# Two graph-attention layers over 128 graphs: once-only weight work placed as steps of the pipeline, other load order at the start, and unread products of ones on TensorE

## The chip, the cores and the metric

The kernel runs on one core of one Trainium2 chip. The metric is the device time of one execution in microseconds. Before the change it is 2122.53 us, the median of three runs (2121.38 to 2122.87).

## The reference

128 independent graphs of 128 nodes with 256 features, 8 heads of 32, all in float32. Two layers follow each other; both use the same adjacency as a mask.

```python
# layer 0
q, k, v = x @ Wq + bq, x @ Wk + bk, x @ Wv + bv
attn = softmax(where(adj == 0, -inf, q k^T / sqrt(32)))      # per graph and head
y = (attn @ v) @ Wo + bo + x
x = layernorm(y) * gamma + beta
# layer 1
nx = layernorm(x) * ln1_g + ln1_b
q, k, v = nx @ wq + bq, nx @ wk + bk, nx @ wv + bv
attn = softmax(q k^T / sqrt(32) + where(adj > 0, 0.1 * adj * adj, -inf))
x1 = x + (attn @ v) @ wo + bo
n2 = layernorm(x1) * ln2_g + ln2_b
out = x1 + gelu(n2 @ w1 + b1) @ w2 + b2
```

## The kernel before

Four graphs form a group; 32 groups pass through a software pipeline in which one body works on layer 0 of group i (X), layer 1 of group i-1 and i-2 (Y), and the MLP of group i-2 and i-3. Each engine has its own order of steps in the body, and the bodies -1 to 4 and the last ones are unrolled, with a loop between. The products go through eight PSUM banks; the list JOBS says, in TensorE's order, which bank each product uses and how many groups behind it is. Each weight is split once into a rounded high part and a low part for three-term products; the scales and shifts of the layer norms of layer 1 are folded into weights and biases by once-only products on TensorE (`shift_products`, `second_products`). Before the change this once-only work hangs on steps of group 0: the two sets of products before and after `scores(X, 0, 0)`, `second_weights` and `third_weights` on VectorE before and after the first `mask_scores`. In VectorE's order `mask0(0)`, which waits for the first adjacency, stands before `x_lo(0)`, on which the first projections wait; the first adjacency is issued behind all weights.

Of the kernel before, what the change touches and what calls it, by code (L numbers as in the profile page):

```python
# [17 lines left out]
G = 4  # L18
# [15 lines left out]

JOBS = [
# [26 lines left out]

def uses_before(i, pos):

    same = [q for q in range(len(JOBS)) if BANK[q] == BANK[pos]]

    def count(it):
        n = sum(exists(k - BEHIND[q]) for k in range(FIRST, it) for q in same)
        return n + sum(exists(it - BEHIND[q]) for q in same if q < pos)
    if isinstance(i, int):  # L70
        return count(i)
    return i * len(same) + (count(FIRST_FULL) - FIRST_FULL * len(same))
# [12 lines left out]
def program(nc, x, xT, adj, w):  # L85
    ctx = ExitStack()
    with ctx:
# [6 lines left out]
        def sem(name):  # L94
# [20 lines left out]
        ones = sb("ones", [P, P])  # L115
        power = sb("power", [P, G])
# [18 lines left out]
        pt = sb("pt", [P, G, H, N])  # L135
# [12 lines left out]
        cols_loaded, rows_loaded, wo_loaded, mlp_loaded = (  # L148
            sem("cols_loaded"), sem("rows_loaded"), sem("wo_loaded"), sem("mlp_loaded"))
# [5 lines left out]
        hi_made, hi_copied, lo_made = sem("hi_made"), sem("hi_copied"), sem("lo_made")  # L155
        bias_mm, bias_step, bias_act = sem("bias_mm"), sem("bias_step"), sem("bias_act")
# [24 lines left out]
        carried = sem("carried")  # L181

# [41 lines left out]

        def flat(t):
            return t[:, :, :].rearrange("p a b -> p (a b)")

        probs = [t[:, 0:2, :, :].rearrange("p a h n -> p (a h n)") for t in (pm, pt)]
        raw_qkv = [t[:, 0:6 * D].rearrange("p (c n) -> p c n", c=C) for t in probs]
        raw_o = [r1[:, 0:2, :], r1[:, 2:4, :]]  # L230
        raw_1 = [flat(x1), flat(v[1])]
        raw_2 = [y0[:, 0:2, :], y0[:, 2:4, :]] + [t[:, 6 * D:8 * D].rearrange("p (c n) -> p c n", n=D)
                                                  for t in probs]
        quarters = [slice(k * FC // 4, (k + 1) * FC // 4) for k in range(4)]
# [6 lines left out]
        def _(sp):  # L241
# [8 lines left out]
            def load_qkv(l):  # L250
                for n, part in enumerate(("q", "k", "v")):
                    sp.dma_start(raw_qkv[l][:, :, n * D:(n + 1) * D],  # L252
                                 w[f"w{part}{l}"].rearrange("(c p) n -> p c n", p=P)).then_inc(qkv_loaded[l], 16)

            def load_first():

                load_qkv(0)
                sp.dma_start(par[:, :], w["columns"]).then_inc(cols_loaded, 16)

            def load_rest():  # L260
                for l in (0, 1):
                    sp.dma_start(raw_o[l], w[f"wo{l}"].rearrange("(c p) n -> p c n", p=P)).then_inc(wo_loaded, 16)
                for dst, name in ((bo[0], "bo0"), (gamma, "gamma"), (beta, "beta"), (bo[1], "bo1"), (b2, "b2")):
                    sp.dma_start(dst[:, :], row(name)).then_inc(rows_loaded, 16)
                load_qkv(1)
                for c in range(C):
                    sp.dma_start(raw_1[c], w["w1"][c * P:(c + 1) * P, :]).then_inc(mlp_loaded, 16)
                for raw, part in zip(raw_2, quarters):
                    sp.dma_start(raw, w["w2"].rearrange("(c p) n -> p c n", p=P)[:, part, :]).then_inc(mlp_loaded, 16)

            def load_xT(b):
                if exists(b):
# [17 lines left out]
            def load_adj1(b):  # L290
                if exists(b):
# [5 lines left out]
            def load_adj0(b):  # L297
                if exists(b):
                    if exists(b - 1):
# [3 lines left out]
                      .then_inc(adj0_loaded, 16)  # L303

# [8 lines left out]
        def _(pe):  # L313
# [4 lines left out]
            def first_weights():  # L318
                pe.wait_ge(lo_made, 2 * C)

            bias = ps[6]

            def shift_products():
                pe.wait_ge(bias_step, 2)
                pe.wait_ge(wo_loaded, 32)
                for c in range(C):
                    mm(bias[:, D:2 * D], m1[:, c, :], raw_o[0][:, c, :], start=(c == 0), stop=(c == C - 1))
                pe.wait_ge(qkv_loaded[1], 48)
                for n in range(3 * C):
                    for c in range(C):  # L330
                        last = mm(bias[:, n:n + 1], raw_qkv[1][:, c, n * P:(n + 1) * P],
                                  cols[:, LB, c:c + 1], start=(c == 0), stop=(c == C - 1))
                last.then_inc(bias_mm, 1)
                pe.wait_ge(ident_done, 3)

            def second_products():
                pe.wait_ge(mlp_loaded, 96)
                pe.wait_ge(bias_step, 5)
                for m in range(FC):
                    for c in range(C):  # L340
                        mm(bias[:, m:m + 1], raw_1[c][:, m * P:(m + 1) * P],  # L341
                           lnp[:, 1, c:c + 1], start=(c == 0), stop=(c == C - 1))
                for c in range(C):
                    last = mm(bias[:, D:2 * D], m1[:, C + c, :], raw_o[1][:, c, :], start=(c == 0), stop=(c == C - 1))
                last.then_inc(bias_mm, 1)
# [8 lines left out]

            def scores(l, b, half):
                if exists(b):
                    at_start = isinstance(b, int) and l == 0 and b == 0
                    if at_start and half == 0:
                        shift_products()
                    if at_start and half == 1:  # L360
                        pe.wait_ge(bias_step, 7)
# [14 lines left out]
                    if at_start and half == 0:  # L376
                        second_products()

            def flip(l, b, g, c):
                if exists(b):  # L380
                    pe.wait_ge(norm_done[l], 2 * slot(b, g) + c + 1)
# [5 lines left out]
            def values(l, b, half):  # L387
                if exists(b):
                    out = open_job(b, f"V{l}", half)
                    for g in (2 * half, 2 * half + 1):  # L390
                        v_read = [(f"QKV{l}", 5)] if g == 0 else []
                        taken_all(pe, b, [(f"V{l}", half)], v_read + [(f"F{l}", 2 * g), (f"F{l}", 2 * g + 1)])
                        for h in range(H):
                            j, at = h % HC, (h // HC) * 2 * N + g % 2 * N
                            last = mm(out[j * HD:(j + 1) * HD, at:at + N],  # L395
                                      v[l][:, g, h * HD:(h + 1) * HD], pt[:, g, place(h), :], start=True, stop=True)
# [20 lines left out]
            def out_proj(l, b, j):  # L417
                if exists(b):
                    if l == 0 and j == 0 and isinstance(b, int) and b == 0:
                        pe.wait_ge(lo_made, 2 * C + 2)  # L420
# [7 lines left out]
            def qkv(l, b, n):  # L428
                if exists(b):
                    if n == 0 and l == 0:  # L430
# [5 lines left out]
                    if l == 1 and n == 0 and isinstance(b, int) and b == 0:  # L436
                        pe.wait_ge(lo_made, 4 * C + 2)
# [10 lines left out]
            def mlp_up(b, m):  # L448
                if exists(b):
                    if m == 0:  # L450
                        if isinstance(b, int):
                            pe.wait_ge(lo_made, 5 * C + 6)
                        taken(pe, b, "T2", C - 1)
# [5 lines left out]
            def mlp_down(b, g):  # L459
                if exists(b):  # L460
                    if g == 0:
                        taken(pe, b, "MLP1", FC - 1)
# [129 lines left out]
        def _(dve):  # L592
# [320 lines left out]
```

## Time and profile before

| what | value |
|---|---|
| time, median of 3 | 2122.53 us (2121.38 to 2122.87) |
| profiled execution | 2122.7 us, span 2120.9 us |
| TensorE matmul busy | 2050.4 us, 97% |
| TensorE weight load busy | 1834.9 us, 87% |
| ScalarE busy | 1654.9 us, 78% |
| VectorE busy | 1604.8 us, 76% |
| GpSimd busy | 996.2 us, 47% |
| chain that ended last | TensorE 94%, VectorE 2%, ScalarE 2% |
| mean granted TensorE clock | 0.989 |

The busy shares are averages over three stages: the filling of the pipeline, the steady loop, and the drain. "The chain that ended last" is followed back from the last instruction, at each step to what released it. Engines: PE is TensorE, DVE VectorE, ACT ScalarE, POOL GpSimd, SPq the queue that issues the transfers.

### The profile page before, as it was taken

The numbers are of one execution on the slowest core, as the hardware profiler recorded it, in microseconds if no ns is written. First come the engines' busy times: TensorE is split into PE (matmuls) and PEld (weight loads), VectorE is DVE, ScalarE is ACT, GpSimd is POOL, SyncE is SP. The second block draws the span as 40 slices with busy tenths as digits, with TensorE's granted clock in tenths as the row PEclk, the third lists the DMA queues.
The fourth block names the chain that finished last, engine by engine and source line by source line (L and its number), as shares of the span: only waits on it lengthen the run. The fifth ranks groups of instructions, "written<-read, shape, count | busy, mean of one in ns | idle before, by whom it ended". The sixth has DMA issues, their size and how long they took to land.

```text
span 2120.9 us, 59584 instructions
## 1 busy us (share of the span) xinstructions
PE 2050.4 (97%) x20032; PEld 1834.9 (87%) x20032; DVE 1604.8 (76%) x6917; ACT 1654.9 (78%) x5512; POOL 996.2 (47%) x776
## 2 busy tenths in 40 slices
PE   4689999999999999999999999999999999999997
PEld 4578888998888998988998988899888899888886
DVE  3687787787778787778787778787777878777763
ACT  2578887888887878888878888878888787888773
POOL 0455544545554544554544454454554454555441
PEclk8899999999999999999999999999999999999999
DMA  4011011111011111001111001111101111101000
GB/s 132 31 36 35 8 41 41 40 40 35 5 40 40 40 40 35 15 30 40 40 40 35 28 16 40 40 40 40 35 5 40 40 40 40 35 5 40 27 11 21
DMA packets 80767, 72.80 MB, mean 34 GB/s; under 512 B 3008, under 2 KB 72256, under 8 KB 80704
## 3 DMA queue, kind: packets, MB, share of 16 engines
q1 hardware_dynamic: 80704, 71.98, 10.9%
q8 instruction: 36, 0.59, 0.1%
q14 instruction: 27, 0.22, 0.0%
HBM read 55.20 MB, written 16.78 MB: 34 GB/s over the span
## 4 chain that ended last, share of the span: by engine, by line
PE 94%; DVE 2%; ACT 2%; SPq 1%; POOL 1%; issue 0%; DMA 0%; ACTq 0%; DVEq 0%; POOLq 0%
PE ps L402 67%; PE ps L384 11%; PE ps L372 7%; PE ps L395 6%; PE ps L413 3%; ACT pm L518 1%; DVE pm L688 1%; DMA m<-in_adj 0%; POOL pm L826 0%; PE ps L341 0%; DVE stats L762 0%; ACT hh L573 0%; SPq L252 0%; ACT ps L574 0%; DVE xy L777 0%
## 5 line engine op out<-in xcount | busy, mean ns | idle before, releaser
L518 ACT ACTIVATE pm<-pm,nmax 128x128 f32<-128x128 f32 x2048 | 793.0, 392 | 77.5 <-DVE nmax L688 77.1
L826 POOL TENSOR_TENSOR pm<-pm,rinv 128x512 f32<-128x512 f32 x512 | 524.1, 1044 | 624.2 <-DVE rinv L706 623.4
L688 DVE CUSTOM_DVE_ANT_0 pm<-ps,m 128x128 f32<-128x128 f32 x2048 | 453.0, 285 | 44.9 <-PE ps L372 44.6
L518 ACT ACTIVATION_READ_ACCUMULATOR pm<-pm,nmax 128x1 f32 x2048 | 390.2, 191 | 0.0
L384 PE MATMUL ps<-ident,pm 128*128 128x128 f32 x2048 | 294.3, 277 | 5.8 <-POOL pm L826 3.8
L402 PE MATMUL ps<-w2h,hh 128*128 128x256 f32 x1024 | 294.8, 288 | 4.4 <-DVE hl L784 4.4
L402 PE MATMUL ps<-w2l,hh 128*128 128x256 f32 x1024 | 289.6, 283 | 0.0
L402 PE MATMUL ps<-w2h,hl 128*128 128x256 f32 x1024 | 289.6, 283 | 0.0
L384 PEld LDWEIGHTS ps<-ident,pm 128*128 128x128 f32 x2048 | 238.7, 141 | 53.2 <-issue 13.8
L711 DVE COPY pt<-ps 128x512 f32<-128x512 f32 x256 | 174.7, 683 | 136.4 <-PE ps L384 136.2
L833 POOL TENSOR_TENSOR rstd<-veps,power 128x4 f32<-128x4 f32 x96 | 97.3, 1014 | 354.7 <-DVE veps L770 354.7
L784 DVE TENSOR_TENSOR hl<-ps,hh 128x512 fp32r<-128x512 f32 x256 | 173.8, 688 | 80.4 <-ACT ps L574 75.6
L402 PE MATMUL ps<-acth,w1h 128*128 128x512 f32 x512 | 209.0, 408 | 2.1 <-DVE actl L725 2.1
L402 PEld LDWEIGHTS ps<-w2h,hh 128*128 128x128 f32 x1024 | 196.0, 191 | 6.3 <-DVE hl L784 5.2
L402 PE MATMUL ps<-acth,w1l 128*128 128x512 f32 x512 | 200.8, 392 | 0.0
L402 PE MATMUL ps<-actl,w1h 128*128 128x512 f32 x512 | 200.7, 392 | 0.0
L573 ACT ACTIVATE hh<-ps,b 128x512 fp32r<-128x512 f32 x256 | 180.4, 705 | 22.3 <-PE ps L402 17.4
L402 PEld LDWEIGHTS ps<-w2l,hh 128*128 128x128 f32 x1024 | 196.2, 192 | 1.1
L402 PEld LDWEIGHTS ps<-w2h,hl 128*128 128x128 f32 x1024 | 196.1, 191 | 0.0
L532 ACT ACTIVATE oth<-ps 128x512 fp32r<-128x512 f32 x128 | 78.4, 612 | 145.9 <-PE ps L395 145.9
L526 ACT ACTIVATE pt<-ps 128x512 f32<-128x512 f32 x256 | 150.5, 588 | 38.9 <-PE ps L384 36.8
L574 ACT ACTIVATE ps<-ps,b 128x512 f32<-128x512 f32 x256 | 173.7, 679 | 0.0
(126 smaller groups left out, 5168.4 us busy)
## 6 DMA issues: line engine op xcount, KB each, us to landing
xTr<-in_xT SPq DMA_DIRECT2D x32, 512.0 KB, 4.6
xy<-in_x SPq DMA_DIRECT2D x32, 512.0 KB, 5.4
out<-x SPq DMA_DIRECT2D x32, 512.0 KB, 3.0
m<-in_adj SPq DMA_DIRECT2D x32, 256.0 KB, 2.7
a<-in_adj SPq DMA_DIRECT2D x32, 256.0 KB, 2.9
r<-in_wo SPq DMA_DIRECT2D x2, 256.0 KB, 6.0
x<-in_w SPq DMA_DIRECT2D x1, 512.0 KB, 8.1
v<-in_w SPq DMA_DIRECT2D x1, 512.0 KB, 7.2
```

What stands on the lines that cost most here:

```text
L372: last = mm(outs[r][:, at:at + N], q[l][rows, c, gs], k[l][rows, c, gs], start=True, stop=True)
L384: last = nc.tensor.transpose(out[:, j * N:(j + 1) * N], pm[:, g, c * HC + j, :], ident[:, :])
L395: last = mm(out[j * HD:(j + 1) * HD, at:at + N], v[l][:, g, h * HD:(h + 1) * HD], pt[:, g, place(h), :], start=True, stop=True)
L402: last = mm(out, pick(parts[a], c), wpick(wparts[b], c), start=(n == 0), stop=(n == len(terms) - 1))
L518: last = nc.scalar.activation(pm[:, g, h, :], pm[:, g, h, :], ACT.Exp, bias=nmax[:, g, h:h + 1], scale=-1.0, accum_out=rsum[:, g, h:h + 1])
L526: nc.scalar.activation(pt[:, g, 0:HC, :], src[:, :].rearrange("p (h q) -> p h q", h=HC), ACT.Copy).then_inc(free_of(f"F{l}", 2 * g), 1)
L573: nc.scalar.activation(hh[0][:, m, :], src[:, :], ACT.Gelu, bias=b1[:, m:m + 1])
L574: nc.scalar.activation(src[:, :], src[:, :], ACT.Gelu, bias=b1[:, m:m + 1]).then_inc(h_hi, 1)
L688: last = nc.vector.tensor_tensor_reduce(out=pm[:, g, h, :], in0=src[:, at:at + N], in1=m[:, g, :], scale=1.0, scalar=3e38, op0=ALU.add, op ...
L711: nc.vector.tensor_copy(pt[:, g, HC:H, :], src[:, :].rearrange("p (h q) -> p h q", h=HC))\
L784: tt(hh[1][:, m, :], bank_of("MLP1", m)[:, :], hh[0][:, m, :].bitcast(F32), ALU.subtract).then_inc(free_of("MLP1", m), 1)
L826: tt(pm[:, g, hs, :], pm[:, g, hs, :], rinv[:, g, hs].rearrange("p (h a) -> p h a", a=1).to_broadcast([P, HC, N]), ALU.mult).then_inc(norm ...
```

## The change

The weights' splits and the once-only products become steps of the bodies of their own, which act for group 0 alone; the products get a job ("BIAS") and a bank like any other. `load_first` also issues the first group's x transposed and both copies of its adjacency, ahead of all weights but those of the first projections. The high and low parts of wo and w2 are made on ScalarE and GpSimd. `pt` is doubled, one half for each layer; the half of layer 1 holds raw w1 and w2 at first. Before its first body TensorE issues 18 products of ones whose result is not read. The body of every engine is in another order, and starts at another point; JOBS has other banks. The number of products of a group is the same.

```diff
-        raw_1 = [flat(x1), flat(v[1])]
+        stage = pt[:, G:2 * G, :, :].rearrange("p a h n -> p (a h n)")
...
+        raw_1 = [stage[:, c * F:(c + 1) * F] for c in range(C)]
+        raw_2 = stage[:, C * F:].rearrange("p (c n) -> p c n", n=D)
...
+            def load_first():
...
+                sp.dma_start(par[:, :], w["columns"]).then_inc(cols_loaded, 16)
+                load_xT(0, ahead=True)
+                load_adj0(0, ahead=True)
+                load_adj1(0, ahead=True)
...
+            def warm():
+                pe.wait_ge(ones_done, 1)
+                for _ in range(18):
+                    mm(bank_of("QKV0", 0)[:, 0:P], ones[:, :], ones[:, :], start=True, stop=True)
...
+            def shift_products(b):
+                if first(b):
+                    pe.wait_ge(rows_of_bv, 1)
+                    pe.wait_ge(wo_loaded, 32)
+                    pe.wait_ge(qkv_loaded[1], 48 * C)
+                    out = open_job(b, "BIAS", 0)
...
+            def second_products(b):
+                if first(b):
+                    pe.wait_ge(rows_of_bv, 2)
...
             def body(i):
-                scores(X, i, 0); values(Y, i - 2, 0); flip(Y, i - 2, 2, 0); flip(Y, i - 2, 2, 1); mlp_down(i - 3, 3)
...
-                flip(Y, i - 1, 1, 0); flip(Y, i - 1, 1, 1); mlp_down(i - 2, 2)
-
-            iterate(pe, body, {FIRST: first_weights})
+                qkv(X, i, 2); mlp_down(i - 3, 0); mlp_down(i - 3, 1); qkv(X, i, 3); flip(Y, i - 2, 1, 0)
+                flip(Y, i - 2, 1, 1); mlp_down(i - 3, 2); scores(X, i, 0); values(Y, i - 2, 0); flip(Y, i - 2, 2, 0)
...
+                qkv(Y, i - 1, 1); flip(X, i, 0, 1); qkv(Y, i - 1, 2); shift_products(i); qkv(Y, i - 1, 3)
...
+                second_products(i); flip(Y, i - 1, 0, 1); qkv(X, i + 1, 0); qkv(X, i + 1, 1)
+
+            iterate(pe, body, {FIRST: warm})
...
+            def split_qkv1(b, c):
+                if first(b):
+                    dve.wait_ge(qkv_loaded[1], 48 * C)
+                    dve.wait_ge(lgq_done, 1)
+                    split(wqkv_hi[1], wqkv_lo[1], 2 * c, qkv_parts(1, c, lgq[:, c:c + 1], cols[:, LG, c:c + 1]))
...
             def mask_scores(l, b, g, c):
                 if exists(b):
-                    at_start = isinstance(b, int) and b == 0 and l == 0 and g == 0
-                    if at_start and c == 0:
-                        second_weights()
...
-                    if at_start and c == 1:
-                        third_weights()
...
             def body(i):
...
+                copy_pt(X, i - 1, 3); split_qkv1(i - 1, 0); residual("WO0", i - 1, 0); recip(Y, i - 2, 0)
...
+                split_h(i - 3, 4); split_h(i - 3, 5); split_qkv1(i - 1, 1); split_h(i - 3, 6); x_lo(i, 0); x_lo(i, 1)
+                residual("WO0", i - 1, 1); norm_stats(0, i - 1); split_h(i - 3, 7); norm_rows(0, i - 1); mask0(i)
...
+                mask_scores(X, i, 3, 0); norm_stats(2, i - 2); mask_scores(X, i, 3, 1); split_w1(i - 1, 0)
+                copy_pt(X, i, 0); norm_rows(2, i - 2); split_w1(i - 1, 1); recip(X, i, 2); shifts(i)
```

## Rows read from the trace of the kernel before

**Rows 1.** Chain that ended last, first 170 us: start, duration (us), engine, tile, line.

```profile
17.27 8.59 DMA m<-in_adj
...
26.31 1.21 DVE actl L731 x2
27.66 7.60 PE ps L402 x24
...
38.72 2.02 PE ps L372 x32
40.74 6.92 PE ps L341 x32
...
53.99 0.28 DVE pm L688
```

**Rows 2.** Windows: busy us per engine (instructions), granted TensorE clock, DMA share, GB/s.

```profile
0.00:10.00 10.00, 0.00 (x0) 0.00 (x0) 3.59 (x11) 2.44 (x4) 0.88 (x8) 1.00 0.71 207
...
448.00:2000.00 1552.00, 1552.00 (x15392) 1392.92 (x15391) 1220.79 (x5309) 1267.17 (x4235) 763.61 (x590) 1.00 0.11 33
```

More of the change, by code:

```diff
@@ L60, with first, held @@
 BANK = [job[3] for job in JOBS]
+def first(b):
+    return isinstance(b, int) and b == 0
 def uses_before(i, pos):
     same = [q for q in range(len(JOBS)) if BANK[q] == BANK[pos]]
+    def held(q, b):
+        return first(b) if JOBS[q][0] == "BIAS" else exists(b)
     def count(it):
-        n = sum(exists(k - BEHIND[q]) for k in range(FIRST, it) for q in same)
-        return n + sum(exists(it - BEHIND[q]) for q in same if q < pos)
+        n = sum(held(q, k - BEHIND[q]) for k in range(FIRST, it) for q in same)
+        return n + sum(held(q, it - BEHIND[q]) for q in same if q < pos)
     if isinstance(i, int):
         return count(i)
-    return i * len(same) + (count(FIRST_FULL) - FIRST_FULL * len(same))
+    every = sum(JOBS[q][0] != "BIAS" for q in same)
+    return i * every + (count(FIRST_FULL) - FIRST_FULL * every)
 def place(h):
@@ L147, in program @@
         qkv_loaded = [sem(f"qkv_loaded{l}") for l in (0, 1)]
-        cols_loaded, rows_loaded, wo_loaded, mlp_loaded = (
-            sem("cols_loaded"), sem("rows_loaded"), sem("wo_loaded"), sem("mlp_loaded"))
+        cols_loaded, rows_loaded, wo_loaded, w1_loaded, w2_loaded = (
+            sem(name) for name in ("cols_loaded", "rows_loaded", "wo_loaded", "w1_loaded", "w2_loaded"))
         x_loaded, xT_loaded, adj0_loaded, adj1_loaded = (
@@ L181, in program, with staged_read @@
         carried = sem("carried")
+        def staged_read(eng, half):
+            if half == 0:
+                eng.wait_ge(w1_lo, C)
+                taken(eng, 0, "BIAS", 1)
+            else:
+                eng.wait_ge(w2_lo, 2)
         def need(eng, s, n):
@@ L223, in iterate, with pt_slot @@
                 body(i)
+        def pt_slot(l, g):
+            return l * G + g
         def flat(t):
             return t[:, :, :].rearrange("p a b -> p (a b)")
-        probs = [t[:, 0:2, :, :].rearrange("p a h n -> p (a h n)") for t in (pm, pt)]
-        raw_qkv = [t[:, 0:6 * D].rearrange("p (c n) -> p c n", c=C) for t in probs]
+        stage = pt[:, G:2 * G, :, :].rearrange("p a h n -> p (a h n)")
+        raw_qkv = [[pm[:, 2 * c:2 * c + 2, :, :].rearrange("p a h n -> p (a h n)")[:, 0:3 * D] for c in range(C)],
+                   [flat(t)[:, 0:3 * D] for t in (x1, v[1])]]
         raw_o = [r1[:, 0:2, :], r1[:, 2:4, :]]
-        raw_1 = [flat(x1), flat(v[1])]
-        raw_2 = [y0[:, 0:2, :], y0[:, 2:4, :]] + [t[:, 6 * D:8 * D].rearrange("p (c n) -> p c n", n=D)
-                                                  for t in probs]
-        quarters = [slice(k * FC // 4, (k + 1) * FC // 4) for k in range(4)]
+        raw_1 = [stage[:, c * F:(c + 1) * F] for c in range(C)]
+        raw_2 = stage[:, C * F:].rearrange("p (c n) -> p c n", n=D)
         BQ, BK, BV, LG, LB = 0, 2, 4, 6, 7
@@ L248, in row, with load_xT @@
                 return w[name].rearrange("(a n) -> a n", a=1).to_broadcast([P, D])
[L250 to L272, printed above, removed]
+            def load_xT(b, ahead=False):
+                if exists(b) and (ahead or not first(b)):
                     need(sp, act_hi[0], C * b)
@@ L288, in load_x, with load_adj1 @@
                       .then_inc(x_loaded, 16)
-            def load_adj1(b):
-                if exists(b):
+            def load_adj1(b, ahead=False):
+                if exists(b) and (ahead or not first(b)):
                     need(sp, mask1_done, b)
@@ L295, in load_adj1, with load_adj0 @@
                       .then_inc(adj1_loaded, 16)
-            def load_adj0(b):
-                if exists(b):
+            def load_adj0(b, ahead=False):
+                if exists(b) and (ahead or not first(b)):
                     if exists(b - 1):
@@ L303, in load_adj0, with load_rest @@
                       .then_inc(adj0_loaded, 16)
+            def load_first():
+                raw = pm[:, :, :, :].rearrange("p (c a) h n -> p c (a h n)", c=C)
+                for n, part in enumerate(("q", "k", "v")):
+                    sp.dma_start(raw[:, :, n * D:(n + 1) * D],
+                                 w[f"w{part}0"].rearrange("(c p) n -> p c n", p=P)).then_inc(qkv_loaded[0], 16)
+                sp.dma_start(par[:, :], w["columns"]).then_inc(cols_loaded, 16)
+                load_xT(0, ahead=True)
+                load_adj0(0, ahead=True)
+                load_adj1(0, ahead=True)
+            def load_rest():
+                for l in (0, 1):
+                    sp.dma_start(raw_o[l], w[f"wo{l}"].rearrange("(c p) n -> p c n", p=P)).then_inc(wo_loaded, 16)
+                for c in range(C):
+                    for n, part in enumerate(("q", "k", "v")):
+                        sp.dma_start(raw_qkv[1][c][:, n * D:(n + 1) * D],
+                                     w[f"w{part}1"][c * P:(c + 1) * P, :]).then_inc(qkv_loaded[1], 16)
+                for dst, name in ((bo[0], "bo0"), (gamma, "gamma"), (beta, "beta"), (bo[1], "bo1"), (b2, "b2")):
+                    sp.dma_start(dst[:, :], row(name)).then_inc(rows_loaded, 16)
+                for c in range(C):
+                    sp.dma_start(raw_1[c], w["w1"][c * P:(c + 1) * P, :]).then_inc(w1_loaded, 16)
+                sp.dma_start(raw_2, w["w2"].rearrange("(c p) n -> p c n", p=P)).then_inc(w2_loaded, 16)
             def body(i):
@@ L353, in full @@
                 last.then_inc(job_full[BANK[POS[name, n]]], 1)
+            def shift_products(b):
[4 more added lines that the diff above has]
+                    out = open_job(b, "BIAS", 0)
+                    for c in range(C):
+                        mm(out[:, D:2 * D], bv_rows[:, 0, c, :], raw_o[0][:, c, :], start=(c == 0), stop=(c == C - 1))
+                    for n in range(3 * C):
+                        for c in range(C):
+                            last = mm(out[:, n:n + 1], raw_qkv[1][c][:, n * P:(n + 1) * P],
+                                      cols[:, LB, c:c + 1], start=(c == 0), stop=(c == C - 1))
+                    full(last, "BIAS", 0)
+            def second_products(b):
+                if first(b):
+                    pe.wait_ge(rows_of_bv, 2)
+                    pe.wait_ge(w1_loaded, 32)
+                    out = open_job(b, "BIAS", 1)
+                    for c in range(C):
+                        mm(out[:, D:2 * D], bv_rows[:, 1, c, :], raw_o[1][:, c, :], start=(c == 0), stop=(c == C - 1))
+                    for m in range(FC):
+                        for c in range(C):
+                            last = mm(out[:, m:m + 1], raw_1[c][:, m * P:(m + 1) * P],
+                                      lnp[:, 1, c:c + 1], start=(c == 0), stop=(c == C - 1))
+                    full(last, "BIAS", 1)
             def scores(l, b, half):
                 if exists(b):
[L357 to L361, printed above, removed]
                     jobs = [(f"S{l}", HC * half + r) for r in range(HC)]
@@ L375, in scores @@
                                     full(last, *jobs[r])
-                    if at_start and half == 0:
-                        second_products()
             def flip(l, b, g, c):
                 if exists(b):
+                    if first(b) and l == 0 and g == 0 and c == 0:
+                        pe.wait_ge(ident_done, 3)
                     pe.wait_ge(norm_done[l], 2 * slot(b, g) + c + 1)
@@ L418, in out_proj @@
                 if exists(b):
-                    if l == 0 and j == 0 and isinstance(b, int) and b == 0:
-                        pe.wait_ge(lo_made, 2 * C + 2)
+                    if first(b):
+                        pe.wait_ge(wo_lo, l + 1)
                     taken(pe, b, f"V{l}", j)
@@ L429, in qkv @@
                 if exists(b):
+                    if n == 0 and first(b):
+                        pe.wait_ge(wqkv_lo[l], 2 * C)
                     if n == 0 and l == 0:
@@ L450, in mlp_up @@
                     if m == 0:
-                        if isinstance(b, int):
-                            pe.wait_ge(lo_made, 5 * C + 6)
+                        if first(b):
+                            pe.wait_ge(w1_lo, C)
                         taken(pe, b, "T2", C - 1)
@@ L461, in mlp_down @@
                     if g == 0:
+                        if first(b):
+                            pe.wait_ge(w2_lo, 2)
                         taken(pe, b, "MLP1", FC - 1)
@@ L469, in body @@
             def body(i):
-                scores(X, i, 0); values(Y, i - 2, 0); flip(Y, i - 2, 2, 0); flip(Y, i - 2, 2, 1); mlp_down(i - 3, 3)
-                flip(Y, i - 2, 3, 0); qkv(X, i, 4); qkv(X, i, 5); flip_rows("T1", i - 1, 0); flip(Y, i - 2, 3, 1)
-                flip_rows("T1", i - 1, 1); out_proj(Y, i - 2, 0); values(Y, i - 2, 1); scores(X, i, 1)
-                qkv(Y, i - 1, 0); flip(X, i, 0, 0); out_proj(Y, i - 2, 1); qkv(Y, i - 1, 1); qkv(Y, i - 1, 2)
-                flip(X, i, 0, 1); qkv(Y, i - 1, 3); flip(X, i, 1, 0); flip(X, i, 1, 1); qkv(Y, i - 1, 4)
@@ L475, in body @@
-                qkv(Y, i - 1, 5); flip_rows("T2", i - 2, 0); flip_rows("T2", i - 2, 1); scores(Y, i - 1, 0)
-                values(X, i, 0); flip(X, i, 2, 0); mlp_up(i - 2, 0); mlp_up(i - 2, 1); flip(X, i, 2, 1)
-                flip(X, i, 3, 0); mlp_up(i - 2, 2); flip(X, i, 3, 1); mlp_up(i - 2, 3); mlp_up(i - 2, 4)
-                values(X, i, 1); out_proj(X, i, 0); mlp_up(i - 2, 5); mlp_up(i - 2, 6); mlp_up(i - 2, 7)
-                out_proj(X, i, 1); scores(Y, i - 1, 1); flip(Y, i - 1, 0, 0); qkv(X, i + 1, 0); flip(Y, i - 1, 0, 1)
@@ new lines, in body @@
+                qkv(X, i, 5); flip_rows("T1", i - 1, 0); flip_rows("T1", i - 1, 1); values(Y, i - 2, 1)
+                scores(X, i, 1); flip(X, i, 0, 0); out_proj(Y, i - 2, 0); qkv(Y, i - 1, 0); out_proj(Y, i - 2, 1)
+                qkv(Y, i - 1, 1); flip(X, i, 0, 1); qkv(Y, i - 1, 2); shift_products(i); qkv(Y, i - 1, 3)
+                flip(X, i, 1, 0); qkv(Y, i - 1, 4); qkv(Y, i - 1, 5); flip(X, i, 1, 1); flip_rows("T2", i - 2, 0)
+                flip_rows("T2", i - 2, 1); scores(Y, i - 1, 0); values(X, i, 0); flip(X, i, 2, 0); flip(X, i, 2, 1)
@@ L486, in _ @@
+                mlp_up(i - 2, 0); mlp_up(i - 2, 1); flip(X, i, 3, 0); flip(X, i, 3, 1); mlp_up(i - 2, 2)
+                out_proj(X, i, 0); mlp_up(i - 2, 3); mlp_up(i - 2, 4); mlp_up(i - 2, 5); values(X, i, 1)
+                flip(Y, i - 1, 0, 0); mlp_up(i - 2, 6); mlp_up(i - 2, 7); out_proj(X, i, 1); scores(Y, i - 1, 1)
+                second_products(i); flip(Y, i - 1, 0, 1); qkv(X, i + 1, 0); qkv(X, i + 1, 1)
+            iterate(pe, body, {FIRST: warm})
         @block.scalar
@@ L495, in before_first, with copy_wo, copy_w2 @@
                 copy_biases(0)
-            def split_wo():
-                sc.wait_ge(wo_loaded, 32)
-                for l in (0, 1):
-                    nc.scalar.activation(wo[l][0][:, :, :], raw_o[l], ACT.Copy).then_inc(hi_copied, 1)
-            def layer1_biases():
-                sc.wait_ge(bias_step, 4)
-                copy_biases(1)
-            def split_w2():
-                sc.wait_ge(mlp_loaded, 96)
-                for raw, part in zip(raw_2, quarters):
-                    nc.scalar.activation(w2[0][:, part, :], raw, ACT.Copy).then_inc(hi_copied, 1)
+            def copy_wo(b):
+                if first(b):
+                    sc.wait_ge(wo_loaded, 32)
+                    for l in (0, 1):
+                        nc.scalar.activation(wo[l][0][:, :, :], raw_o[l], ACT.Copy).then_inc(wo_hi, 1)
+            def copy_w2(b):
+                if first(b):
+                    sc.wait_ge(w2_loaded, 16)
+                    for part in range(4):
+                        cs = slice(part * FC // 4, (part + 1) * FC // 4)
+                        nc.scalar.activation(w2[0][:, cs, :], raw_2[:, cs, :], ACT.Copy).then_inc(w2_hi, 1)
             def exp(l, b, g, c):
@@ L524, in copy_pt @@
                 if exists(b):
+                    if first(b) and l == 1 and g % 2 == 0:
+                        staged_read(sc, g // 2)
                     src = filled(sc, b, f"F{l}", 2 * g)
-                    nc.scalar.activation(pt[:, g, 0:HC, :], src[:, :].rearrange("p (h q) -> p h q", h=HC),
+                    nc.scalar.activation(pt[:, pt_slot(l, g), 0:HC, :], src[:, :].rearrange("p (h q) -> p h q", h=HC),
                                          ACT.Copy).then_inc(free_of(f"F{l}", 2 * g), 1)
@@ L537, in q_out @@
                 if exists(b):
-                    if l == 1 and c == 0 and isinstance(b, int) and b == 0:
-                        layer1_biases()
+                    if l == 1 and c == 0 and first(b):
+                        taken(sc, b, "BIAS", 0)
+                        copy_biases(1)
                     src = filled(sc, b, f"QKV{l}", c)
@@ L542, in q_out @@
                                          bias=nbq[:, l, c:c + 1]).then_inc(free_of(f"QKV{l}", c), 1)
-                    if l == 0 and c == C - 1 and isinstance(b, int) and b == 0:
-                        split_wo()
-                        split_w2()
             def k_out(l, b, c):
                 if exists(b):
+                    if l == 1 and first(b):
+                        taken(sc, b, "BIAS", 0)
                     src = filled(sc, b, f"QKV{l}", C + c)
@@ L569, in gelu @@
                 if exists(b):
-                    if isinstance(b, int) and b == 0 and m == 0:
-                        sc.wait_ge(bias_step, 6)
+                    if first(b) and m == 0:
+                        sc.wait_ge(bias2_done, 1)
                     src = filled(sc, b, "MLP1", m)
@@ L593, in _ @@
             tt, ts = nc.vector.tensor_tensor, nc.vector.tensor_scalar
-            def split(first, parts):
-                own = [p for p in parts if p[4]]
-                for h, _, raw, by, _ in own:
-                    ts(h, raw, by, None, ALU.mult).then_inc(hi_made, 1)
-                dve.wait_ge(hi_made, first[0] + len(own))
-                if len(own) < len(parts):
-                    dve.wait_ge(hi_copied, first[1] + len(parts) - len(own))
-                for h, lo, raw, by, _ in parts:
-                    nc.vector.scalar_tensor_tensor(lo, raw, by, h.bitcast(F32), ALU.mult, ALU.subtract)\
-                      .then_inc(lo_made, 1)
@@ L609, in qkv_parts, with split @@
-            def qkv_parts(l, q_scale, scale):
-                return [(wqkv[l][0][:, c, n], wqkv[l][1][:, c, n], raw_qkv[l][:, c, n], by(c), True)
-                        for c in range(C) for n, by in ((slice(0, D), q_scale), (slice(D, 3 * D), scale))]
+            def split(hi, lo, before, parts):
+                for h, _, raw, by in parts:
+                    ts(h, raw, by, None, ALU.mult).then_inc(hi, 1)
+                dve.wait_ge(hi, before + len(parts))
+                for h, low, raw, by in parts:
+                    nc.vector.scalar_tensor_tensor(low, raw, by, h.bitcast(F32), ALU.mult, ALU.subtract)\
+                      .then_inc(lo, 1)
@@ L614, in first_weights, with qkv_parts, rows_of @@
+            def qkv_parts(l, c, q_scale, scale):
+                return [(wqkv[l][0][:, c, n], wqkv[l][1][:, c, n], raw_qkv[l][c][:, n], by)
+                        for n, by in ((slice(0, D), q_scale), (slice(D, 3 * D), scale))]
+            def rows_of(n, l):
+                for c in range(C):
+                    last = ts(bv_rows[:, n, c, :], ones[:, :], cols[:, BV + l, c:c + 1], None, ALU.mult)
+                last.then_inc(rows_of_bv, 1)
             def first_weights():
                 dve.wait_ge(qkv_loaded[0], 48)
-                split((0, 0), qkv_parts(0, lambda c: -SCALE, lambda c: 1.0))
+                for c in range(C):
+                    split(wqkv_hi[0], wqkv_lo[0], 2 * c, qkv_parts(0, c, -SCALE, 1.0))
@@ L638, in third_weights @@
-            def third_weights():
-                dve.wait_ge(qkv_loaded[1], 48)
-                dve.wait_ge(bias_step, 3)
-                split((2 * C, 2), qkv_parts(1, lambda c: lgq[:, c:c + 1], lambda c: cols[:, LG, c:c + 1])
-                      + [(w2[0][:, part, :], w2[1][:, part, :], raw, 1.0, False)
-                         for raw, part in zip(raw_2, quarters)])
-                dve.wait_ge(bias_mm, 2)
-                bias = ps[6]
-                tt(b1[:, :], b1raw, bias[:, 0:FC], ALU.add).then_inc(bias_step, 1)
-                tt(bo[1][:, :], bo[1][:, :], bias[:, D:2 * D], ALU.add).then_inc(bias_step, 1)
-                for c in range(C):
-                    split((4 * C + c, 6), [(w1[0][:, c, :], w1[1][:, c, :], raw_1[c], lnp[:, 0, c:c + 1], True)])
+                rows_of(0, 0)
@@ new lines, in shifts @@
+            def shifts(b):
+                if first(b):
+                    dve.wait_ge(rows_loaded, 80)
+                    bias = filled(dve, b, "BIAS", 0)
+                    tt(bo[0][:, :], bo[0][:, :], bias[:, D:2 * D], ALU.add).then_inc(bias1_done, 1)
+                    for n, to in ((0, BQ + 1), (1, BK + 1), (2, BV + 1)):
+                        last = tt(cols[:, to, :], cols[:, to, :], bias[:, n * C:(n + 1) * C], ALU.add)
+                    last.then_inc(free_of("BIAS", 0), 1)
+                    taken(dve, b, "BIAS", 0)
+                    rows_of(1, 1)
@@ new lines, in second_shifts @@
+            def second_shifts(b):
+                if first(b):
+                    bias = filled(dve, b, "BIAS", 1)
+                    tt(b1[:, :], b1raw, bias[:, 0:FC], ALU.add).then_inc(bias2_done, 1)
+                    tt(bo[1][:, :], bo[1][:, :], bias[:, D:2 * D], ALU.add).then_inc(free_of("BIAS", 1), 1)
+            def split_qkv1(b, c):
+                if first(b):
+                    dve.wait_ge(qkv_loaded[1], 48 * C)
+                    dve.wait_ge(lgq_done, 1)
+                    split(wqkv_hi[1], wqkv_lo[1], 2 * c, qkv_parts(1, c, lgq[:, c:c + 1], cols[:, LG, c:c + 1]))
@@ L652, in mask0, with split_w1 @@
+            def split_w1(b, c):
+                if first(b):
+                    dve.wait_ge(w1_loaded, 32)
+                    split(w1_hi, w1_lo, c, [(w1[0][:, c, :], w1[1][:, c, :], raw_1[c], lnp[:, 0, c:c + 1])])
             def mask0(b):
@@ L709, in copy_pt @@
                 if exists(b):
+                    if first(b) and l == 1 and g % 2 == 0:
+                        staged_read(dve, g // 2)
                     src = filled(dve, b, f"F{l}", 2 * g + 1)
-                    nc.vector.tensor_copy(pt[:, g, HC:H, :], src[:, :].rearrange("p (h q) -> p h q", h=HC))\
+                    nc.vector.tensor_copy(pt[:, pt_slot(l, g), HC:H, :], src[:, :].rearrange("p (h q) -> p h q", h=HC))\
                       .then_inc(free_of(f"F{l}", 2 * g + 1), 1)
@@ L787, in body @@
             def body(i):
-                mask_scores(Y, i - 2, 1, 1); out_lo(X, i - 1, 0); copy_pt(X, i - 1, 2); copy_pt(X, i - 1, 3)
-                split_h(i - 3, 0); split_h(i - 3, 1); mask0(i); split_h(i - 3, 2); recip(Y, i - 2, 0)
-                out_lo(X, i - 1, 1); residual("WO0", i - 1, 0); split_h(i - 3, 3); split_h(i - 3, 4)
-                split_h(i - 3, 5); split_h(i - 3, 6); x_lo(i, 0); x_lo(i, 1); residual("WO0", i - 1, 1)
-                norm_stats(0, i - 1); split_h(i - 3, 7); copy_pt(Y, i - 2, 0); norm_rows(0, i - 1)
@@ L828, in normalise, with lo_wo, lo_w2 @@
                        ALU.mult).then_inc(norm_done[l], 1)
+            def lo_wo(b):
+                if first(b):
+                    for l in (0, 1):
+                        pool.wait_ge(wo_hi, l + 1)
+                        tt(wo[l][1][:, :, :], raw_o[l], wo[l][0][:, :, :].bitcast(F32), ALU.subtract).then_inc(wo_lo, 1)
+            def lo_w2(b, part):
+                if first(b):
+                    pool.wait_ge(w2_hi, 2 * (part + 1))
+                    cs = slice(part * FC // 2, (part + 1) * FC // 2)
+                    tt(w2[1][:, cs, :], raw_2[:, cs, :], w2[0][:, cs, :].bitcast(F32), ALU.subtract).then_inc(w2_lo, 1)
             def root(k, b):
@@ L836, in add_bo1 @@
                 if exists(b):
-                    if isinstance(b, int) and b == 0:
-                        pool.wait_ge(bias_step, 7)
+                    if first(b):
+                        taken(pool, b, "BIAS", 1)
                     if exists(b - 1):
@@ L850, in add_bo0 @@
                 if exists(b):
-                    if isinstance(b, int) and b == 0:
+                    if first(b):
                         pool.wait_ge(rows_loaded, 80)
-                        pool.wait_ge(bias_step, 3)
+                        pool.wait_ge(bias1_done, 1)
                     pool.wait_ge(x_loaded, 16 * (b + 1))
```

112 lines of the change are left out of this document (37 added, 75 removed), and 23 rows, old and new, of the table JOBS.

## The prediction

> TensorE bounds the steady loop: from 448 to 2000 us it is busy for the whole window at full clock, and the other engines have slack [rows 2]. Page 1 counts 20,032 TensorE products, 64 of them once-only, so a group has 624, and 15,392 in 1552 us make about 62.9 us a group. The change takes none of this away; what it can win is in the fill.
>
> There the first projections start at 27.66 us, because VectorE makes x_lo only after mask0, whose adjacency is issued at 17.27 us behind all weights and lands at 25.86 us [rows 1]. VectorE's first weights are split within the first 10 us (3.59 us busy) [rows 2]. With x and adjacency ahead, and x_lo before mask0, I estimate 1.21 us of x_lo behind the split and a start near 12.5 us: 15 us won.
>
> The second gain lies between scores and masks. The scores start at 38.72 us and take 2.02 us; the first mask of scores comes at 53.99 us, so 13 us pass, filled by splits on VectorE while TensorE does 6.92 us of second products [rows 1]. Moved behind group 0's attention, most of that leaves the chain, and so do about 3.5 us of shift products between projections and scores. Together the first mask should come some 32 us earlier.
>
> Some comes back: the layer 1 splits, about 4 us, now stand in VectorE's order between group 0's values and its norm, and the products still have to run, 5 us or so. The warm products I price at under 2 us of gain, as projections start at full clock. The sum is 15 + 13 + 3.5 + 1.5 - 4 - 5 to the nearest microsecond or so: 24 less; better overlap in the next bodies may return some of the 9. I take 29 us off, 2093 us.
>
> The strongest way to slower: the new orders open a stall in the steady loop, where 1.3 us a group over 32 groups costs 42 us and gives 2135 us.
>
> I predict 2093 us, range 2077 to 2108; chances 0.88 faster, 0.04 within 0.2%, 0.08 slower.

## The result

| | before | after |
|---|---|---|
| time, median of 4 | 2122.52 us (2121.38 to 2122.87) | 2096.14 us (2092.73 to 2097.92) |
| profiled execution | 2122.7 us, span 2120.9 us | 2097.92 us, span 2096.1 us |
| TensorE matmul busy | 2050.4 us, 97% | 2054.4 us, 98% |
| VectorE / ScalarE / GpSimd busy | 76% / 78% / 47% | 76% / 79% / 48% |
| mean granted TensorE clock | 0.989 | 0.989 |

The ratio is 0.9875 with a 95% interval of 0.9858 to 0.9892: 26.4 us faster. The profiled execution after the change was the slowest of its four, so between the two traces the difference is 24.8 us.

The start of the chain that ended last, in the kernel after (start us, duration us, engine, tile, line):

```profile
9.63 1.21 DVE actl L755 x2
...
10.97 7.02 PE ps L428 x24
...
18.85 1.18 PE ps L398 x30
...
20.32 0.29 DVE pm L712
...
21.29 6.27 ACT pm L545 x32
...
28.04 6.17 ACT pm L545 x32
```

Against [rows 1]: the wait for the adjacency is gone, the projections start at 10.97 us instead of 27.66 us (16.7 us earlier), no products stand between projections and scores, and no splits between the masks. From 21.29 us on the chain runs through ScalarE's exponentials, 64 in 12.8 us with one copy between them.

The same event in both kernels, GpSimd's first normalisation (it divides the first graph's exponentials by their sums), in the timeline of GpSimd. Before:

```profile
57.15 2.04 POOL L826 TENSOR_TENSOR pm<-pm,rinv 128x512 f32<-128x512 f32 x2 [55.50 <-DVE rinv L706]
```

After:

```profile
24.80 2.04 POOL L850 TENSOR_TENSOR pm<-pm,rinv 128x512 f32<-128x512 f32 x2 [2.95 <-DVE rinv L728]
```

It comes 32.35 us earlier. Each group has one such step that can be followed through the whole run: VectorE's statistics of the first layer norm. In VectorE's timeline, for groups 0, 2, 29 and 31, before:

```profile
76.86 1.41 DVE L762 BATCH_NORM_STATS2 stats<-xy 128x6 f32<-128x256 f32 x4
...
181.16 1.41 DVE L762 BATCH_NORM_STATS2 stats<-xy 128x6 f32<-128x256 f32 x4
...
1883.90 1.41 DVE L762 BATCH_NORM_STATS2 stats<-xy 128x6 f32<-128x256 f32 x4
...
2009.67 1.41 DVE L762 BATCH_NORM_STATS2 stats<-xy 128x6 f32<-128x256 f32 x4
```

After:

```profile
50.49 1.41 DVE L786 BATCH_NORM_STATS2 stats<-xy 128x6 f32<-128x256 f32 x4
...
156.39 1.41 DVE L786 BATCH_NORM_STATS2 stats<-xy 128x6 f32<-128x256 f32 x4
...
1856.61 1.41 DVE L786 BATCH_NORM_STATS2 stats<-xy 128x6 f32<-128x256 f32 x4
...
1982.19 1.40 DVE L786 BATCH_NORM_STATS2 stats<-xy 128x6 f32<-128x256 f32 x4
```

The lead is 26.4 us at group 0 and 24.8 us at group 2, so 7.6 of the 32.35 us are given back while the pipeline fills. From group 2 to group 29 it grows to 27.3 us: a group takes (1883.90 - 181.16) / 27 = 63.06 us before and (1856.61 - 156.39) / 27 = 62.97 us after. It is 27.5 us at group 31, and 24.8 us at the end: the drain costs 2.7 us. There the last 48 products of w1 and the last 96 of w2 run, in windows of TensorE alone (busy us and count, granted clock, DMA share, GB/s). After:

```profile
2062.50:2076.60 14.10, 13.99 (x48) 0.78 0.00 0
2078.70:2092.00 13.30, 13.24 (x96) 0.87 0.01 1
```

Before:

```profile
2090.30:2102.90 12.60, 12.59 (x48) 0.88 0.00 1
2105.00:2116.80 11.80, 11.74 (x96) 1.00 0.01 1
```

The same products take 2.9 us more at a lower granted clock. The steady loop is as full as before [rows 2], window of 448 to 1960 us, columns as there. After:

```profile
448.00:1960.00 1512.00, 1512.00 (x14984) 1359.64 (x14983) 1184.66 (x5161) 1233.84 (x4133) 749.84 (x577) 1.00 0.10 33
```

Before, in the same window:

```profile
448.00:1960.00 1512.00, 1512.00 (x14965) 1356.72 (x14964) 1187.90 (x5157) 1236.27 (x4124) 745.96 (x576) 1.00 0.11 33
```

TensorE is busy throughout in both; the 19 products more, 0.13%, are the 0.09 us a group again.

### The profile page after: what moved, and what is told of

Its sections match the earlier page's. It is cut to its first block, busy times and chain, and to the rows that moved or that the text cites. A ratio compares the mean times of both kernels' runs of the same rounds, so it can differ in the third digit from the quotient of the medians.

```text
span 2096.1 us, 60010 instructions
## 1 busy us (share of the span) xinstructions
PE 2054.4 (98%) x20068; PEld 1841.9 (88%) x20068; DVE 1599.3 (76%) x6911; ACT 1649.3 (79%) x5512; POOL 1008.0 (48%) x780
## 4 chain that ended last, share of the span: by engine, by line
PE 95%; DVE 2%; ACT 2%; issue 0%; POOL 0%; DMA 0%; SPq 0%; ACTq 0%; DVEq 0%
PE ps L428 68%; PE ps L410 11%; PE ps L398 6%; PE ps L421 6%; PE ps L439 3%; ACT pm L545 1%; DVE pm L712 0%; DVE stats L786 0%; ACT hh L602 0%; ACT ps L603 0%; DVE actl L755 0%; DMA pm<-in_wv 0%; DVE xy L801 0%; ACT pt L555 0%; POOL rstd L869 0%
## 5 line engine op out<-in xcount | busy, mean ns | idle before, releaser
L545 ACT ACTIVATION_READ_ACCUMULATOR pm<-pm,nmax 128x1 f32 x2048 | 395.2, 193 | 0.0
L410 PEld LDWEIGHTS ps<-ident,pm 128*128 128x128 f32 x2048 | 233.2, 142 | 46.2 <-issue 19.6
L808 DVE TENSOR_TENSOR hl<-ps,hh 128x512 fp32r<-128x512 f32 x256 | 169.5, 682 | 57.8 <-ACT ps L603 57.3
L712 DVE DVE_READ_ACCUMULATOR2_ANT nmax<- 128x1 f32 x2048 | 170.8, 83 | 0.0
```

What stands on the lines that cost most here:

```text
L410: last = nc.tensor.transpose(out[:, j * N:(j + 1) * N], pm[:, g, c * HC + j, :], ident[:, :])
L545: last = nc.scalar.activation(pm[:, g, h, :], pm[:, g, h, :], ACT.Exp, bias=nmax[:, g, h:h + 1], scale=-1.0, accum_out=rsum[:, g, h:h + 1])
L712: last = nc.vector.tensor_tensor_reduce(out=pm[:, g, h, :], in0=src[:, at:at + N], in1=m[:, g, :], scale=1.0, scalar=3e38, op0=ALU.add, op ...
L808: tt(hh[1][:, m, :], bank_of("MLP1", m)[:, :], hh[0][:, m, :].bitcast(F32), ALU.subtract).then_inc(free_of("MLP1", m), 1)
```

## The experiments

**The load order alone, on the kernel before.**

```diff
                 sp.dma_start(par[:, :], w["columns"]).then_inc(cols_loaded, 16)
+                load_xT(0, True); load_adj0(0, True); load_adj1(0, True)
...
```

The three loads then skip group 0 in the bodies.

> The kernel before, with only the load order of the change: the first x transposed and both first adjacencies are issued ahead of the later weights; splits and products stay around the first scores and masks. Theory A (two gains of about 15 us in series, an earlier start and once-only work taken from between the first projections and the second graph's masks): the first projections start near 12 us, but the products wait for the layer 1 weights and VectorE still makes all splits before the second graph's masks, so the first normalise on GpSimd comes at about 43 us where the changed kernel has 24.8 us; time about 2108 us. Rival B (earlier data is the whole cause, the once-only work would fit beside the attention either way): time within 3 us of the changed kernel's 2096 us. Rival C (the products of ones are the cause): time within 3 us of 2122 us.

Measured: 2113.86 us, ratio 0.9965 (0.9953 to 0.9978), 7.6 us less than the 2121.45 us of before on the same chip; 10.5 us less between the profiled executions. The first normalisation came at 46.65 us, not 43. B and C both fall; A's time was some 6 us too low. Its chain, start of the run:

```profile
16.93 7.72 DMA pt<-in_w
24.68 2.19 ACT w2h L510 x4
26.86 1.16 ACT k L551 x2
28.16 2.09 PE ps L373 x32
```

The projections did start 16.9 us earlier, at 10.72 us, but the scores only 10.5 us earlier than in [rows 1]: ScalarE copies w2 ahead of the keys, and w2 is the last weight to land, at 24.65 us. With the late start that wait had been covered.

**The once-only work put back, on the kernel after.**

```diff
-                flip(Y, i - 2, 1, 1); mlp_down(i - 3, 2); scores(X, i, 0); values(Y, i - 2, 0); flip(Y, i - 2, 2, 0)
+                flip(Y, i - 2, 1, 1); mlp_down(i - 3, 2); shift_products(i); scores(X, i, 0); second_products(i); values(Y, i - 2, 0); flip(Y, i - 2, 2, 0)
...
-                mask_scores(X, i, 0, 0); recip(Y, i - 2, 3); mask_scores(X, i, 0, 1); mask_scores(X, i, 1, 0)
+                shifts(i); mask_scores(X, i, 0, 0); recip(Y, i - 2, 3); mask_scores(X, i, 0, 1)
+                split_qkv1(i, 0); split_qkv1(i, 1); second_shifts(i); split_w1(i, 0); split_w1(i, 1)
+                mask_scores(X, i, 1, 0)
```

The same calls are taken out of their later places, and the two BIAS jobs stand in banks 0 and 3 around S0.

> The changed kernel with the once-only work alone put back around the first scores: shift products before scores(X, 0, 0), second products behind it, and on VectorE the shifts ahead of the first masks and the splits of layer 1's projections and of w1 behind the second step of masks; loads ahead, products of ones and the body orders stay. Theory A: the projections still start near 11 us, the second graph's masks come 12 us or more later than at 22 us; the second products and splits no longer stand in the next body, which returns about 4 us, so the time is 2102 to 2106 us. Rival B: the work is only moved and the sum is the same, 2094 to 2098 us.

Measured: 2108.02 us, ratio 0.9939 (0.9922 to 0.9955), about 12 us slower than the change. Rival B falls; A had the sign, and its range ended 2 us too low. Chain of this kernel:

```profile
19.15 2.57 PE ps L369 x24
...
25.78 0.67 DVE wqkv1h L627 x2
...
33.75 0.28 DVE pm L712
```

The second graph's masks begin at 33.75 us instead of 22.02 us, 11.7 us later, and group 0's norm statistics at 60.91 instead of 50.49 us, 10.4 us later; at group 2's (164.79 against 156.39 us) 8.4 us are left, so 3.3 us came back, where A expected about 4. The profiled execution, 2105.33 us, was the fastest of its four and only 7.4 us slower than that of the change, where the medians are 11.9 us apart: the size of this part is known no better than that.

**The start put back, on the kernel after.**

```diff
-                load_adj0(0, ahead=True)
-                load_adj1(0, ahead=True)
...
                 sp.dma_start(raw_2, w["w2"].rearrange("(c p) n -> p c n", p=P)).then_inc(w2_loaded, 16)
+                load_adj0(0, ahead=True)
+                load_adj1(0, ahead=True)
...
-                split_h(i - 3, 4); split_h(i - 3, 5); split_qkv1(i - 1, 1); split_h(i - 3, 6); x_lo(i, 0); x_lo(i, 1)
+                split_h(i - 3, 4); split_h(i - 3, 5); split_qkv1(i - 1, 1); split_h(i - 3, 6); mask0(i); x_lo(i, 0); x_lo(i, 1)
...
```

> The changed kernel with the start alone put back: both first adjacencies are issued behind all weights and mask0 stands before x_lo on VectorE; everything else of the change stays. Theory A: the projections start at about 27 us as before the change, 16 us later, nothing in the chain behind takes that up, and the time is 2110 to 2114 us. Rival D (the fill is bound by the arrival of the later weights or by ScalarE's exponentials, not by the start): under half of it returns, below 2104 us.

Measured: 2109.64 us, ratio 0.9942 (0.9925 to 0.9958), 13.5 us slower than the change, just under the 14 to 18 us of A. Chain of this kernel:

```profile
14.28 10.96 DMA m<-in_adj
...
27.04 7.68 PE ps L428 x24
```

The projections start 16.1 us later than in the change; at group 2's norm statistics (170.70 us) 14.3 us of that are left. D falls.

**Without the products of ones, on the kernel after.**

```diff
-            iterate(pe, body, {FIRST: warm})
+            iterate(pe, body, {})
```

> The changed kernel without the 18 unread products of ones. Theory A: they are worth under 1 us, since the projections behind them still begin at the slow spacing (0.43 us from one 512-column product to the next against 0.23 us later), for 6 products with them and 9 in the kernel before; time 2096 to 2097 us, inside the spread of the runs. Rival C: they carry a large part of the gain, 2105 us or more.

Measured: 2092.58 us (2091.61 to 2096.66), ratio 0.9863 (0.9846 to 0.9879), an interval that overlaps the change's: no loss to be seen. C falls. TensorE's timeline, projections of group 0, without ones:

```profile
11.07 0.63 PE L428 MATMUL ps<-actl,wqkv0h 128*128 128x512 f32 x1
11.50 0.63 PE L428 MATMUL ps<-acth,wqkv0l 128*128 128x512 f32 x1
...
16.87 0.40 PE L428 MATMUL ps<-acth,wqkv0h 128*128 128x512 f32 x1
17.10 0.39 PE L428 MATMUL ps<-actl,wqkv0h 128*128 128x512 f32 x1
```

With ones, in the kernel after:

```profile
1.00 7.12 PE L349 MATMUL ps<-ones 128*128 128x128 f32 x36 [1.00 <-POOL ones L836]
...
11.54 0.63 PE L428 MATMUL ps<-actl,wqkv0h 128*128 128x512 f32 x1
11.97 0.63 PE L428 MATMUL ps<-acth,wqkv0l 128*128 128x512 f32 x1
...
13.97 0.39 PE L428 MATMUL ps<-actl,wqkv0h 128*128 128x512 f32 x1
14.20 0.39 PE L428 MATMUL ps<-acth,wqkv0l 128*128 128x512 f32 x1
```

The spacing of starts tells the clock: 0.43 us, then 0.23 us. The fast spacing begins at 16.9 us without ones and at 14.0 us with them, and the first normalisation comes 1.1 us later without (25.92 against 24.80 us). At group 0's norm statistics 0.3 us are left (50.82 against 50.49 us), and at group 2's the kernel without ones is 0.4 us ahead (155.99 against 156.39 us). Nor is the later fast spacing shown to be due to the ones: in the traces of the other kernels the slow products number 8, 9 and 13 with ones and 6, 8 and 9 without, so the six and fourteen here lie within what differs from one execution to the next.

**Both parts put back together, on the kernel after.** The edits of the second and third experiment in one kernel.

> The changed kernel with both parts put back together: first adjacencies behind all weights and mask0 before x_lo, and the shift and second products and VectorE's splits around the first scores and masks. What is left of the change is the body order, the doubled pt, the products of ones, and wo's and w2's parts on ScalarE and GpSimd. Theory A (the two parts, about 13 and 12 us when put back singly, are the whole gain and add up): 2117 to 2122 us. Rival E (they overlap: with a late start the once-only work hides behind the arrival of the weights, so that the second part costs little once the first is back): 2109 to 2114 us.

Measured: 2122.4 us, ratio 0.9999 (0.9989 to 1.0008), 0.4 us above A's range. The gain is gone; E falls. GpSimd's timeline of this kernel:

```profile
55.15 2.04 POOL L852 TENSOR_TENSOR pm<-pm,rinv 128x512 f32<-128x512 f32 x2 [16.60 <-DVE rinv L728]
```

The first normalisation is back near the 57.15 us of before. What is left of the change is nothing in sum, but not in each stage: at group 2's norm statistics this kernel is 1.1 us later than before (182.26 us), from there to group 29 it gains 2.5 us, and from group 31 to the end it loses 1.6 us.

**The load order and one ScalarE step, on the kernel before.** The first experiment, and beside it:

```diff
                         split_wo()
-                        split_w2()
...
                                          bias=cols[:, BK + l, c:c + 1]).then_inc(free_of(f"QKV{l}", C + c), 1)
+                    if l == 0 and c == C - 1 and isinstance(b, int) and b == 0:
+                        split_w2()
```

> The kernel before with the load order of the change, and beside it one step moved: ScalarE's copies of w2, which wait until all weights have landed, stand behind the copies of layer 0's keys instead of ahead of them. With the loads alone the first scores waited 5.61 us for these keys. If that wait is what cut the 17 us of earlier start to 10.5 us, the first scores start near 22.5 us instead of 28.2 us, the second products near 25 us, when the last weights have landed, and the kernel takes about 5 us less than with the loads alone, 2107 to 2110 us. If VectorE's splits alone set the time, it stays at 2112 to 2115 us.

Measured: 2107.51 us, ratio 0.9927 (0.991 to 0.9944), 6.4 us less than with the loads alone, 8 us by the two ratios. TensorE's timeline:

```profile
22.59 1.17 PE L373 MATMUL ps<-k,q 32*128 32x128 f32 x32
25.44 0.59 PE L342 MATMUL ps<-par,x 128*128 128x1 f32 x2 [1.67 <-DMA pt<-in_w]
```

The scores start 5.6 us earlier and the second products as soon as the last weights are there: the wait for w2 on ScalarE was what had cut the earlier start.

## Why the prediction was right

The main cause: the fill of the pipeline lost two stretches that stood one behind the other. The first projections no longer wait for an adjacency that was issued behind all weights (start at 10.97 us instead of 27.66 us), and the once-only products and splits no longer stand between group 0's projections and its second graph's masks. Putting back only the late start made the changed kernel 13.5 us slower (2109.64 us), putting back only the place of the products and splits made it about 12 us slower (2108.02 us), and with both back it took 2122.4 us, the time of the kernel before (ratio 0.9999). So the two carry the whole 26.4 us, and within the spread of the runs they add up: by the ratios, 0.9942 and 0.9939 against 0.9875, the single costs are 0.0067 and 0.0064 of the time, 0.0131 together, where the change won 0.0125. The prediction was 2093 us in a range of 2077 to 2108 us; measured were 2096.14 us. The mechanism held, not only the number; the terms that were mis-sized or came out by luck are named below.

- **Start, 15 us forecast** from moving x and the adjacency ahead. It came 16.7 us earlier.
- **Products and splits out of the path, 13 us between scores and masks and 3.5 us of shift products ahead of the scores forecast.** GpSimd's first normalisation, the first step behind these masks, came at 24.80 instead of 57.15 us, 32.35 us earlier, 15.7 us beyond the start. The words were wrong, though: the forecast took the mask at 53.99 us in the chain for the first one. The first graph's eight masks ran from 41.05 us, ahead of the splits, and came only 20.7 us earlier; the chain went through the second graph's, which moved from 53.99 to 22.02 us. VectorE's timeline, the first graph's first mask before:

```profile
41.05 0.29 DVE L688 CUSTOM_DVE_ANT_0 pm<-ps,m 128x128 f32<-128x128 f32 x1 [1.09 <-PE ps L372]
```

  and the second graph's after:

```profile
22.02 0.28 DVE L712 CUSTOM_DVE_ANT_0 pm<-ps,m 128x128 f32<-128x128 f32 x1
```

  A chain shows the step that was last, not the first of its kind.
- **Given back, 4 us for splits and 5 us for products forecast, of which 5 us were taken to return.** Between the first normalisation and group 2's statistics of the first layer norm (a step that VectorE does once for each group) the lead fell from 32.35 to 24.8 us: 7.6 us were given back, near the 9 us. The splits cost about what was forecast, but not as forecast. Only their second half stands in the chain of the kernel after, ahead of group 0's norm: it begins at 44.61 us, and x_lo (`actl`) of group 1 behind it on VectorE at 48.58 us, 3.97 us later. The last of its operations took 2.87 us, where the same one of the first half took 0.74 us at 42.41 us; why was not found. In VectorE's timeline:

```profile
45.79 2.87 DVE L630 SCALAR_TENSOR_TENSOR wqkv1l<-v,par,wqkv1h 128x512 fp32r<-128x512 f32 x1
48.58 1.28 DVE L755 TENSOR_TENSOR actl<-xTr,acth 128x512 fp32r<-128x512 f32 x2
```

  The products stand on another path: x_lo of group 1 is done at 49.86 us, but TensorE's second products hold up group 1's projections until 50.65 us. They began at 46.30 us and take 4.35 us, in TensorE's timeline:

```profile
46.30 1.02 PE L379 MATMUL ps<-r,bv_rows 128*128 128x256 f32 x4
47.16 3.63 PE L382 MATMUL ps<-par,pt 128*128 128x1 f32 x32
50.65 0.48 PE L428 MATMUL ps<-acth,wqkv0h 128*128 128x512 f32 x1
```

  The chain that ended last does not run through these products; what they cost in the end was not tried. Part of the rest is the slow level of TensorE's clock, granted at 0.50 from 32 to 40 us, after TensorE had waited 1.6 us up to 24.70 us and 2.2 us up to 35.05 us (window of TensorE alone, busy us and count, granted clock, DMA share, GB/s):

```profile
32.00:40.00 8.00, 5.75 (x51) 0.50 0.09 26
```

  The sixteen transposes that follow the first values took 3.61 us there; eight such transposes take 0.87 us at 115.97 us, once the clock is at its fast level. The step from the sum of 24 us to the forecast of 29 us had no row behind it. The measured 26.4 us lie between the two, so that the forecast came within 3 us is in part luck.
- **Products of ones, under 2 us forecast, 1.5 us in the sum.** No run shows this gain: without them the kernel took 2092.58 us, with them 2096.14 us, and the intervals of the two ratios overlap. The reason given was wrong too. The projections did not start at full clock in the kernel before: nine products started 0.43 us apart, where later ones start 0.23 us apart. With the ones it was six, without them fourteen; but three other kernels had 8, 9 and 13 with ones and two others 6 and 8 without, so the 1.1 us between the two at the first normalisation cannot be put down to the ones, and at group 0's norm 0.3 us are left of it.
- **Not forecast.** The steady loop is 0.09 us a group shorter, 2.5 us from group 2 to group 29. The changed kernel takes 62.97 us a group also with the start put back, with the once-only work put back, with both put back, and without the ones; the kernel before takes 63.06 us also with the new load order. So this goes with what those four kept (the body orders, the banks, the doubled `pt`); which of these it is was not tried. The drain lost 2.7 us in the profiled execution, with its last 144 products 2.9 us slower at a lower granted clock (0.78 and 0.87 against 0.88 and 1.00). But the four kernels that keep the new orders lost 1.6 to 1.9 us there as well, with their last 96 products as fast as before, and the kernels on the old orders 0.4 us at most: a loss in the drain comes with the new orders. In the two traces compared the loop's gain and the drain's loss cancel, and no step of the forecast had either: that the lead of 24.8 us after the fill is also the difference at the end is luck. The stall in the steady loop that would have made the change slower did not come.

The late start had also covered waits. With the load order alone given to the kernel before, the projections started 16.9 us earlier but the time fell by 7.6 us only (2113.86 us), because ScalarE's copies of w2, ahead of the keys in its order, waited for the last weights until 24.65 us. With that one step moved behind the keys it took 2107.51 us.

## What to carry to other kernels

Once-only work in front of a full pipeline was paid nearly in full here, and is found by asking which of it stands between the first load and the first step that every later group repeats; give it places where the engines already wait. An earlier start is worth only what the next waits let through (16.9 us earlier gave 7.6 us here): look in each engine's order for a wait on a late transfer that stands ahead of a step the chain needs. To see where a gain goes, follow one step that each group has once through both traces: its lead at the first, a middle and the last group divides the difference into fill, loop and drain.

## What the runs showed of the hardware

- In the kernel without the products of ones, in its first projections, the granted clock of the window from 10.5 to 15.5 us is given as 1.00, while the products start 0.43 us apart, twice the later spacing:

```profile
10.50:15.50 5.00, 4.99 (x12) 1.00 0.84 217
```

  512 columns in 0.427 us are 1.2 columns a nanosecond, the lower of the two levels. At the start of a run the spacing of like products tells more than that column. The Trainium skill, page "TensorE: Matmul & The Clock Gate", section "Wait — 56ns, not 53.3ns?", gives 426.7 ns from start to start for 512 columns while the array is cold; these rows agree. Its section "Seeing it yourself" warns that the trace's clock events have been observed to be unreliable on trn2; here they lack a slow stretch that the spacing shows.
- TensorE was busy with ones from 1.00 to 8.12 us, then idle for 2.85 us, and the projections behind that began at the slow spacing all the same; the granted clock of 11 to 13 us is 0.50. In the traces of the eight kernels, one execution of each, 6, 8, 9 and 13 of the 24 products of the first projections ran at the slow spacing in those with ones, and 6, 8, 9 and 14 in those without (in the one with once-only work put back two came at the fast spacing first, and the eight behind them at the slow one): a difference of this size between two traces shows nothing of the ones.
- The four times of the change lie 5.2 us apart (2092.73 to 2097.92 us), those of before 1.5 us. In the profiled execution of the change the last 96 products took 13.24 us at a granted clock of 0.87, in the seven other traces 11.7 to 11.8 us. Another low stretch stands earlier in the drain of the kernel without ones, 0.57 from 1986 to 1990 us, behind 2.0 us without a product. Why the clock falls in the drain, and not in the same place in each execution, was not found.
